# Where the exact attention scores begin, and how k's parts and the shift rows travel

**Profiler page.** The page is one execution under the profiler, slowest core; times in us unless marked ns, Lnnn a source line. Parts: engine busy times, 40 slices in busy tenths (PEclk is TensorE's granted clock), DMA queues, the critical chain, the costliest instruction groups (busy, mean ns, idle before and its releaser), DMA issues.

```text
span 110.5 us, 2053 instructions; the slowest of 8 cores (109.4 to 110.5 us)
## 1 busy us (share of the span) xinstructions
PE 98.1 (89%) x730; PEld 55.2 (50%) x730; DVE 71.2 (64%) x225; ACT 58.5 (53%) x112; POOL 33.2 (30%) x87
## 2 busy tenths in 40 slices
PE   5999898888995999799999999999897979999910
PEld 2358463527984664244646435533263536647900
DVE  0623369489898809999969847900055880799480
ACT  2501632295786449900049745848693475558181
POOL 3297012620001280000005503506455218592000
PEclk9999999999999999999999999999999999999999
DMA  3999999999300005936710622500000000000003
GB/s 83 171 288 326 311 350 326 332 323 368 124 0 6 0 3 187 195 82 152 169 33 7 159 49 61 163 0 2 0 0 6 0 0 0 0 0 0 6 0 95
DMA packets 4801, 12.09 MB, mean 109 GB/s; under 512 B 781, under 2 KB 3063, under 8 KB 4535
## 3 DMA queue, kind: packets, MB, share of 16 engines
q1 hardware_dynamic: 4485, 11.82, 36.9%
q10 hardware_dynamic: 306, 0.14, 0.4%
HBM read 10.61 MB, written 1.31 MB: 108 GB/s over the span
## 4 chain that ended last, share of the span: by engine, by line
PE 59%; DVE 17%; ACT 11%; DMA 5%; issue 3%; POOL 1%; SPq 0%; ACTq 0%; DVEq 0%
PE banks L610 55%; DMA p<-in_p 5%; DVE mx L1255 4%; ACT probs L556 4%; DVE st L1036 3%; PE banks L725 2%; DVE prod L1085 2%; DVE x L1077 2%; PE banks L635 1%; DVE mv L1042 1%; ACT wdnT L491 1%; DVE xn L1114 1%; ACT logs L447 1%; ACT x L604 1%; ACT probs L494 1%
## 5 line engine op out<-in xcount | busy, mean ns | idle before, releaser
L1255 DVE TENSOR_REDUCE mx<-banks 128x1 f32<-128x512 f32 (+3 forms) x44 | 25.3, 640 | 3.6 <-PE banks L610 3.2
L556 ACT ACTIVATE probs<-banks 128x1024 f32<-128x1024 f32 x20 | 19.8, 1024 | 13.5 <-PE banks L610 13.2
L610 PE MATMUL banks<-idle 128*128 128x512 bf16 x80 | 24.1, 414 | 1.6 <-DVE idle L1141 1.2
L399 POOL TENSOR_SCALAR_AFFINE_SELECT probs<-probs 128x256 f32<-128x256 f32 (+1 forms) x21 | 8.8, 439 | 28.5 <-ACT probs L556 28.2
L610 PE MATMUL banks<-k_in_group,q_in_place 128*128 128x512 bf16 (+3 forms) x64 | 16.5, 303 | 0.8 <-DVE mx L1255 0.4
L610 PE MATMUL banks<-Q,K 73*128 73x384 bf16 (+2 forms) x64 | 13.6, 301 | 0.0
L610 PEld LDWEIGHTS banks<-idle 128*128 128x128 bf16 x80 | 7.8, 103 | 9.9 <-issue 1.7
L610 PE MATMUL banks<-probs,V 128*32 128x256 f32 (+3 forms) x144 | 11.1, 410 | 0.6 <-POOL probs L399 0.5
L610 PE MATMUL banks<-causal,ident 128*128 128x128 bf16 (+1 forms) x52 | 11.6, 231 | 0.0
L610 PEld LDWEIGHTS banks<-k_in_group,q_in_place 128*128 128x128 bf16 x64 | 5.6, 97 | 7.8 <-DVE mx L1255 5.2
L610 PE MATMUL banks<-xT,p 128*128 128x256 f32 (+2 forms) x24 | 9.3, 509 | 0.1
(11 more groups left out here) (149 smaller groups left out, 154.4 us busy)
## 6 DMA issues: line engine op xcount, KB each, us to landing
TW1T<-in_TW1T SPq DMA_DIRECT2D x1, 2048.0 KB, 18.1
TW2T<-in_TW2T SPq DMA_DIRECT2D x1, 2048.0 KB, 23.8
p<-in_p SPq DMA_DIRECT2D x2, 704.0 KB, 9.6
Q<-q_parts SPq DMA_DIRECT2D x12, 96.0 KB
K<-k_parts SPq DMA_DIRECT2D x12, 96.0 KB
p<-in_p SPq DMA_DIRECT2D x1, 828.0 KB, 11.4
k_parts<-qkp SPq DMA_DIRECT2D x2, 256.0 KB, 3.5
p<-in_p SPq DMA_DIRECT2D x1, 448.0 KB, 6.8
```

Source lines behind the costliest of these rows:

```text
L399: last = nc.gpsimd.affine_select(out=diagonals, in_=diagonals, pattern=[[0, diagonals.shape[1]], [1, P]], base=0, channel_multiplier=-1, c ...
L556: nc.scalar.activation(probs[:, g % 2, 2 * j:2 * j + 2, :], ps[:, bank:bank + 2, :], ACT.Exp, scale=SCALE)\
L610: return nc.tensor.matmul(o, lhsT, rhs, start=start, stop=stop, **kw)
L1255: nc.vector.tensor_reduce(out=mx[:, first:first + heads, t], in_=scores, op=ALU.max, axis=AX_X)\
```

**Old kernel.**

| what | value |
|---|---|
| time, median of 3 runs | 112.04 us (112.01 to 112.23) |
| the profiled execution's own time | 112.27 us |
| its span on core 3 | 110.5 us |
| spans of the 8 cores | 109.4 to 110.5 us |
| TensorE matmul busy | 98.1 us, 89% |
| VectorE busy | 71.2 us, 64% |
| ScalarE busy | 58.5 us, 53% |
| GpSimd busy | 33.2 us, 30% |
| exponential of two banks, mean | 1.024 us, 20 of them |
| maximum of one bank, mean | 0.640 us, 44 of them |
| chain that ended last: TensorE, VectorE, ScalarE | 59%, 17%, 11% |

**Reference program.**

```python
x = x + _layernorm(_L1_attn_ref(_layernorm(x, axis=-1), ...), axis=-1)

def _L1_attn_ref(x, Wq, bq, Wk, bk, Wv, bv):      # s = 512, h = 16, hd = 8
    q = jnp.einsum('bse,hde->bshd', x, Wq) + bq
    k = jnp.einsum('bse,hde->bshd', x, Wk) + bk
    v = jnp.einsum('bse,hde->bshd', x, Wv) + bv
    mask = jnp.triu(jnp.full((s, s), -jnp.inf, dtype=x.dtype), k=1)
    scores = (jnp.einsum('bqhd,bkhd->bhqk', q, k) + mask) * inv_scale
    attn = jax.nn.softmax(scores, axis=-1)
    out = jnp.einsum('bhqk,bkhd->bqhd', attn, v)
    return out.reshape(b, s, h * hd)
```

**Patch.**

- Three parts of k are kept in DRAM once each, in place of five places of which two are repeats. The loads of K for a group are five in place of three; those of Q stay three.
- The loads of groups 1 to 3 are issued after the shift row of the group before has landed.
- Before the exact scores come 11 + 8 banks of maxima in place of 11 + 11, and 8 + 2 idle matmuls in place of 11 + 5. After exact banks 19, 20 and 21 two banks of maxima are made in place of one.
- A group's maxima are turned after one bank of the next group, in place of two; ScalarE copies the shift rows of groups 1 and 2 after the third exponential of a group, in place of the second.
- The maxima use two PSUM banks by turns from bank 29 on, in place of 32. The last group's maxima are turned after exact bank 23, as before.

```diff
-K_PLACES = 2 * PARTS - 1
+K_PIECES = ((0, 0, 0, 3), (1, 0, 1, 2), (1, 2, 0, 1), (2, 0, 2, 1), (2, 1, 0, 2))
...
-THREE_BANKS = 32
+THREE_BANKS = 29
 LATE_PAIR = 14
-SHIFT_TURN = 2
-SHIFT_AFTER = 1
+SHIFT_TURN = 1
+SHIFT_AFTER = (2, 2, 1)
+TWO_AFTER = (19, 20, 21)
+SHIFT_LAST_AFTER = 23
...
-WARM_STACKS = (1, 5)
-LEAD = 11
+WARM_STACKS = (1, 2)
+LEAD = 8
...
-    return 4 + n % 3 if n < THREE_BANKS else 4 + n % 2
+    return 4 + n % 3 if n < THREE_BANKS else 4 + (n - THREE_BANKS) % 2
...
-        k_dram = nc.dram_tensor("k_parts", (K_PLACES, HD, H, S), BF16).ap()
+        k_dram = nc.dram_tensor("k_parts", (PARTS, HD, H, S), BF16).ap()
...
             def keep_k(i):
                 sp.wait_ge(a_pk, i + 1)
-                places = len(range(i, K_PLACES, PARTS))
-                sp.dma_start(k_dram[i:K_PLACES:PARTS].rearrange("n d h s -> (d h) n s"),
-                             qkp[:, i, 1, :].unsqueeze(1).to_broadcast([P, places, S])).then_inc(a_kept[1][i], 16)
+                sp.dma_start(k_dram[i].rearrange("d h s -> (d h) s"), qkp[:, i, 1, :]).then_inc(a_kept[1][i], 16)
...
-            def spread_k(g, i):
-                if g == 0 and i == 0:
+            def spread_k(g):
+                if g == 0:
                     for j in range(PARTS):
                         sp.wait_ge(a_kept[1][j], 16)
                 heads = slice(g * HG, (g + 1) * HG)
-                sp.dma_start(K[i * PARTS * HD:(i + 1) * PARTS * HD, heads],
-                             k_dram[i:i + PARTS, :, heads].rearrange("j d h s -> (j d) (h s)")).then_inc(a_spread[g], 16)
+                for place, row, part, n in K_PIECES:
+                    at = (place * PARTS + row) * HD
+                    sp.dma_start(K[at:at + n * HD, heads],
+                                 k_dram[part:part + n, :, heads].rearrange("j d h s -> (j d) (h s)")).then_inc(a_spread[g], 16)
...
             spread(0)
             for g in range(1, G):
+                sp.wait_ge(a_shifted[g - 1], 16)
                 spread(g)
                 shift(g)
...
-                    if j == SHIFT_AFTER and g < G - 1:
+                    if g < G - 1 and j == SHIFT_AFTER[g]:
                         shift(g + 1)
...
-                    pe.wait_ge(a_spread[g], 16 * 2 * PARTS)
+                    pe.wait_ge(a_spread[g], 16 * (PARTS + len(K_PIECES)))
...
-                next_maxima(1)
-                if n == NMAX * (G - 1) - LEAD + 1:
+                next_maxima(2 if n in TWO_AFTER else 1)
+                if n == SHIFT_LAST_AFTER:
                     shift_turn(G - 1)
```

More of the change, by code:

```diff
@@ L301, in spread @@
                     spread_q(g, i)
-                for i in range(PARTS):
-                    spread_k(g, i)
+                spread_k(g)
             for i in range(PARTS):
```

**Estimate beforehand.** The prediction took TensorE, with hardly a gap from 52 to 76 us, as the bound; 2.4 - 0.6 - 1.4 = 0.4 us gained from 112.04 gave 111.6 us, 8 times in 10 between 110.9 and 112.4.

**After the run.** The edit cost 0.51% of the run time.

The changed kernel takes 112.68 us (median of 10 runs, 112.49 to 112.78) beside 112.06 us of the kernel before (10 runs, 111.75 to 112.55). The ratio is 1.0051, with a 95% interval of 1.0037 to 1.0065: slower by 0.5%.

What follows compares the result with a forecast made beforehand.

Steps and rivals of the forecast that it cites:

- The exact scores begin 2.4 us earlier: Start of exact scores on TensorE: three banks and six idle matmuls less bring it from 55.38 to about 53.0 us.
- Group 0's shift row will land in time: Before the exact scores: the row, which took 5.1 us, lands near 52.5 us, so the whole 2.4 us is won.
- Group 1 waits 0.6 us for its shift row: Start of group 1, at 58.6 us: its row, issued about 57.4, lands near 59.2, a new wait of 0.6 us.
- The three postponed banks cost 1.3 to 1.8 us, say 1.4: After exact banks 19 to 21, where VectorE sets the pace at 0.61 us each: three more maxima cost that.
- What TensorE now fills better: Discount in the postponed banks' cost: 1.8 us less this, say 1.3 to 1.8 us.
- The forecast's sum: From the postponed banks on: 2.4 - 0.6 - 1.4 = 0.4 us earlier; what follows the attention unchanged.
- the forecast's own terms: 2.4 us won before the exact scores, 0.6 us lost waiting at group 1, 1.4 us lost at the postponed banks.
- The forecast's way to the other side: Shift rows of groups 1 and 2 late by 1.2 and 0.6 us, plus VectorE's 1.8: 113.2 us at worst, 112.5 if partly.

**Why the prediction was wrong.**

The main cause first. In the stage in which VectorE takes its 44 maxima, TensorE makes the banks for them and has two or three PSUM banks for it, so it can't run further ahead than that. The stage ends when VectorE is nearly through, and the rest of the kernel follows at a fixed distance: the first store comes 35.5 us behind the last maximum, before and after. The change leaves VectorE the same 44 maxima and raises the idle time between them from 3.24 to 3.91 us, and the last maximum ends 0.68 us later. The measured time rose by 0.62 us, from 112.06 to 112.68. With only the turn put back to its old place (the maxima turned after two banks of the next group) the idle time fell to 2.83 us and the time to 111.70 us, ratio 0.9986 (0.9965 to 1.0007): without the turn's new place the change is level with the kernel before. (The turn is the small matmul by which TensorE transposes a group's maxima; it must wait until VectorE has finished them.)

Point by point:

- *The exact scores begin 2.4 us earlier, because three banks and six idle matmuls are gone from in front of them.* Right in its mechanism. Counted from the first maximum it is 2.07 us, and 2.42 us with only the turn put back to its old place. The difference is the turn of group 0's maxima: after only one further bank TensorE waits 0.46 us for VectorE's eleventh maximum, and VectorE then runs dry for 0.27 us.
- *Group 0's shift row will land in time, since the next loads wait for it.* Right: 2.2 us to landing in place of 5.1. With the loads alone changed it landed in 2.5 us, and the time stayed at 112.06 us beside 112.03, ratio 1.0003 (0.9992 to 1.0014). The way of the loads by itself is worth nothing; in the kernel before, group 0's row landed 10.4 to 12.0 us after the first maximum over the eight cores, and the scores now begin at 10.3, so the early start seems to need the new loads, but no run has the early start with the old loads.
- *Group 1 waits 0.6 us for its shift row.* Right in kind, too small: 0.86 us on TensorE, 0.57 us of it idle time on VectorE. With that row copied one exponential earlier, and nothing else changed, the wait went and the ratio fell to 1.0026 (1.0014 to 1.0039).
- *The three postponed banks cost 1.3 to 1.8 us, say 1.4.* The step was sized too low. From exact bank 14 to the weighing of group 1 the stretch grew from 4.80 to 6.95 us; 0.33 of the 2.15 us is a turn that moved into it, which leaves 1.8, VectorE's full 0.61 us for each bank. "What TensorE now fills better" was a discount without a row behind it. With VectorE's late maxima cut to 128 columns the stretch took 5.71 us and the kernel 111.44 us, so 1.24 us of the 1.8 were VectorE's; the other 0.6 us TensorE needs for the three banks itself.
- *The step that failed: the turn's new place was given no price.* The forecast's sum was 2.4 - 0.6 - 1.4 = 0.4 us of gain, and it held no term for turning the maxima after one bank in place of two. That move alone, made in the kernel before, took it from 112.08 to 112.36 us, ratio 1.0021 (1.0010 to 1.0032). In the changed kernel it is worth more: putting it back took away 0.76 us of gaps beside the turns and another 0.32 us at group 1, whose shift row left 0.9 us sooner.

Part of the turn's cost shows up inside the forecast's own terms. With what was measured in place of its three terms the sum is 2.07 - 0.86 - 1.8 = -0.6 us, a loss, near the 0.68 us by which the last maximum moved.

Behind these stands one error of view. The forecast took TensorE as what bounds the stage, because it had hardly a gap, and added up TensorE's savings. But TensorE was busy with idle matmuls and with banks that VectorE had yet to read. Idle matmuls taken out of such an engine are worth only what they shorten VectorE's own gaps: here 0.86 to 0.29 us, 0.57 us for a head start of 2.07. The page before had the number that says so: the 44 maxima, which overlap a little, keep VectorE busy for 25.3 us in a stage of 28.9 us. The Trainium skill has a reason why that work can't be hurried, in VectorE: DVE Perf Modes, under The perf-mode tier table: a tensor_reduce has only its 1x mode, whatever its operands. No run here tries other operands. The section on the TRN2 errata of the same page gives 120 + 512 cycles at 0.96 GHz for 512 elements from PSUM, an estimate of 0.66 us; the trace is near it, with 0.69 us for a maximum that stands alone, but in a row the next one starts after 0.60 to 0.61 us.

The forecast's way to the other side, both shift rows late on top of VectorE's full 1.8 us, came halfway true: the 1.8 us and group 1's wait were there; for group 2's row TensorE had no wait of its own to be seen.

Not settled: the last maximum and the measured time agree within about 0.2 us and not closer. The row copied early gave back 0.3 us of time where the last maximum moved by 0.51; the turn alone cost 0.28 us where it moved by 0.41. Nor was the earlier change to two PSUM banks for the maxima (from bank 29 in place of 32) tried alone. And keeping 22 banks ahead with the idle matmuls alone cut was not tried, so how much of a head start is worth having stays open.

**What to carry to other kernels.**

Where one engine makes banks and a second drains them, count the drainer's idle time between its first and its last piece, before and after: a saving in the maker is worth what it takes off that, however full the maker looks. An instruction of the maker that has to wait for the drainer (here the turn) belongs where another bank has already been made ahead of it; moved one bank forward, it lets the drainer run dry each time. Compare landmarks from the stage's own start, not from the start of the span: here the exact scores begin 2.97 us earlier on core 3 when counted from the span's start, and 2.07 us when counted from the stage's.

**What the runs showed of the hardware.**

The small DMA of 4 KB that carries a shift row took between 1.7 and 5.1 us to land on core 3, by what was in flight when it was issued. It took 1.7 us where the last load before it had been issued 1.6 us earlier or more, also where the next group's loads were issued 0.6 us behind it on the same queue. It took 2.2 to 2.8 us right behind one group's loads, and 2.4 and 3.3 us in two kernels that issued it 0.8 and 0.6 us behind one group's loads. It took 5.1 us (3.5 to 5.1 over the eight cores) with one group's loads before it and another's right behind it, although ScalarE's queue issued it and the sync engine's queue issued the loads. With only the way of k's parts and of the loads changed, the second group's loads being held back until the row had landed, that fell to 2.5 us; but here that paid only together with an earlier use of the row. The Trainium skill says in DMA: Bandwidth & Descriptors, under Queues, rings and completion order, that the queues of ScalarE and of the sync engine run on the same 16 DMA engines, each of which takes packets from the queues by turns. That the small row is held up by traffic of the other queue agrees with it; why that made 3.4 us over the 1.7 no run here shows.

The granted clock of TensorE was 1.00, its higher level of 2.4 GHz, in every stretch from 52 to 76 us of the kernel before and of the changed kernel, with six idle matmuls fewer and an idle time of 0.86 us at group 1 in the latter; none of the difference in this stage is the clock's.
